# Row maxima lead their scores by 14 beats in place of 12, with their transposes, projections and copies moved to suit

## The diff under test

The lag goes from 4 to 2 beats, in every slot. In `odd_slot` and `even_slot` the transposes of the past maxima and of the second own half go two beats sooner, those of the first own half one beat sooner; what stood in those beats (q, k; ctxT, o; one ffn task) goes one beat later. In the sync list of `odd_slot` the store and load of the past maxima go ahead of the stack of keys and of the store of the output. `first_slots`, `last_slots` and the order of the GpSimd lists stay as they are.

```diff
--- before.py
+++ after.py
@@ -45,7 +45,7 @@
 TILES = QUAD * BEATS
 RING = 3
 SECOND_OLDEST = (57, 59)
-LAG = 4
+LAG = 2
 PBUF = 4
 SLOT = D + 1
 
@@ -149,22 +149,22 @@
 
 def odd_slot(i):
 
-    small = {0: ("xnT", i + 1), 1: ("ctx past 3", i - 2), 3: ("q", i + 1), 4: ("k", i + 1),
-             5: ("max own 1", i), 6: ("ffn y", i), 7: ("rctxT", i - 2), 9: ("gate", i - 2), 12: ("fin", i - 2),
-             13: ("max past 0", i - 1), 14: ("v", i + 1), 15: ("ctx own 0", i)}
+    small = {0: ("xnT", i + 1), 1: ("ctx past 3", i - 2), 3: ("max own 1", i), 4: ("q", i + 1),
+             5: ("k", i + 1), 6: ("ffn y", i), 7: ("rctxT", i - 2), 9: ("gate", i - 2), 11: ("max past 0", i - 1),
+             12: ("fin", i - 2), 14: ("v", i + 1), 15: ("ctx own 0", i)}
     pool = [("rsum", i - 2), ("max own 1", i), ("split q", i + 1), ("split k", i + 1), ("mix", i - 2),
             ("gated", i - 2), ("max past 0", i - 1)]
-    sync = [("load x", i + 2), ("max own 1", i), ("store g", i), ("stack q", i + 1), ("stack k", i + 1),
-            ("store out", i - 2), ("max past 0", i - 1)]
+    sync = [("load x", i + 2), ("max own 1", i), ("store g", i), ("stack q", i + 1), ("max past 0", i - 1),
+            ("stack k", i + 1), ("store out", i - 2)]
     return Slot(("own", i), ("past", i - 1), small, pool, sync)
 
 
 def even_slot(i):
 
-    small = {1: ("ffn gate 0", i + 1), 2: ("ctx own 1", i), 3: ("ctxT", i), 4: ("o", i),
-             5: ("max past 1", i - 1), 6: ("ctx past 0", i - 1), 7: ("rq", i), 8: ("ffn up 0", i + 1),
-             9: ("ffn gate 1", i + 1), 10: ("ctx past 1", i - 1), 11: ("ffn up 1", i + 1),
-             12: ("max own 0", i + 1), 13: ("ffn gate 2", i + 1), 14: ("ctx past 2", i - 1),
+    small = {1: ("ffn gate 0", i + 1), 2: ("ctx own 1", i), 3: ("max past 1", i - 1), 4: ("ctxT", i),
+             5: ("o", i), 6: ("ctx past 0", i - 1), 7: ("rq", i), 8: ("ffn up 0", i + 1),
+             9: ("ffn gate 1", i + 1), 10: ("ctx past 1", i - 1), 11: ("max own 0", i + 1),
+             12: ("ffn up 1", i + 1), 13: ("ffn gate 2", i + 1), 14: ("ctx past 2", i - 1),
              15: ("ffn up 2", i + 1)}
     pool = [("max past 1", i - 1), ("split rq", i), ("max own 0", i + 1), ("xn", i + 2)]
     sync = [("load late", i - 1), ("max past 1", i - 1), ("stack rq", i), ("max own 0", i + 1)]
```

## The program it belongs to

```python
xn = layernorm(x)                                      # x: 16 x 512 x 128
q, k, v = xn @ Wq + bq, xn @ Wk + bk, xn @ Wv + bv     # 16 heads, D = 8
ctx = softmax(q @ k.T / sqrt(8)) @ v                   # "own" attention
o = ctx @ Wo + bo
rq = o @ Wrq + brq
rk, rv = past @ Wrk + brk, past @ Wrv + brv            # two past states, 2 x 256 x 128
r = mean over the two of softmax(rq @ rk.T / sqrt(8)) @ rv   # "past" attention
gate = sigmoid(concat(o, r) @ Wg + bg)
s = o * (1 - gate) + r * gate
h = silu(xn @ w_gate.T / 127) * (xn @ w_up.T / 127)
g = silu(h @ w_down.T / 127)
out = x + s * g
```

## Baseline

| | |
|---|---|
| median of 3 runs | 1782.28 us |
| lowest, highest | 1776.57, 1788.05 us |
| profiled execution, its own time | 1794.66 us |
| its span | 1792.5 us |
| granted TensorE clock, mean over the span | 0.969 |
| TensorE busy | 1572.0 us (88%) |
| VectorE busy | 1467.5 us (82%) |
| ScalarE busy | 1260.9 us (70%) |
| GpSimd busy | 416.9 us (23%) |
| chain that ended last | PE 48%, DVE 26%, issue 8%, DMA 8%, SPq 5%, ACT 3% |

### Its profile

The page is one execution under the profiler, slowest core; times in us unless marked ns, Lnnn a source line. Parts: engine busy times, 40 slices in busy tenths (PEclk is TensorE's granted clock), DMA queues, the critical chain, the costliest instruction groups (busy, mean ns, idle before and its releaser), DMA issues.

```text
span 1792.5 us, 34344 instructions
## 1 busy us (share of the span) xinstructions
PE 1572.0 (88%) x9550; PEld 424.1 (24%) x9550; DVE 1467.5 (82%) x2652; ACT 1260.9 (70%) x2404; POOL 416.9 (23%) x642
## 2 busy tenths in 40 slices
PE   2788889899988999889999899898898999899986
PEld 1121222222222222222222222222222222122221
DVE  3677888988887888878988789796898989789981
ACT  1056778877776777767777677776777877678875
POOL 3021122231311313023231312322031242111210
PEclk9999999999998999989999999999999999999998
DMA  6222121111121211112121021311212121201100
GB/s 128 46 69 62 44 69 34 51 51 49 39 71 41 69 45 48 45 38 82 39 65 43 17 81 39 82 39 33 54 37 81 39 74 46 56 9 50 33 23 26
DMA packets 75872, 91.70 MB, mean 51 GB/s; under 512 B 17536, under 2 KB 66176, under 8 KB 70976
## 3 DMA queue, kind: packets, MB, share of 16 engines
q1 hardware_dynamic: 75680, 89.30, 19.1%
HBM read 55.05 MB, written 30.02 MB: 47 GB/s over the span
## 4 chain that ended last, share of the span: by engine, by line
PE 48%; DVE 26%; issue 8%; DMA 8%; SPq 5%; ACT 3%; DVEq 1%; POOL 0%; ACTq 0%; POOLq 0%
PE CT L775 16%; PE MX L742 15%; DVE top_own L902 12%; DVE top_past L902 7%; DMA top_past_d<-topT_past 3%; SPq L487 3%; PE Z L714 3%; PE Z L716 3%; PE Z L719 2%; PE SC L758 2%; PE Z L628 2%; ACT probs L818 2%; DVE hT L971 1%; DMA stack_rq<-top_past_d 1%; DVE recip L939 1%
## 5 line engine op out<-in xcount | busy, mean ns | idle before, releaser
L818 ACT ACTIVATE probs<-SC 128x512 f32<-128x512 f32 x2048 | 1104.6, 599 | 310.8 <-PE SC L758 300.3
L902 DVE TENSOR_REDUCE top_own<-MX 128x1 f32<-128x512 f32 x1024 | 646.0, 683 | 136.5 <-PE MX L742 131.7
L902 DVE TENSOR_REDUCE top_past<-MX 128x2 f32<-128x512 f32 x1024 | 645.5, 686 | 127.0 <-PE MX L742 121.0
L742 PE MATMUL MX<-stack_k,stack_q 64*128 64x512 bf16 x1024 | 329.8, 399 | 58.8 <-DVE top_own L902 21.4
L758 PE MATMUL SC<-stack_rq,stack_rk 64*128 64x512 bf16 x960 | 309.2, 394 | 25.0 <-DMA stack_rq<-top_past_d 24.8
L758 PE MATMUL SC<-stack_q,stack_k 64*128 64x512 bf16 x1024 | 322.8, 388 | 6.4 <-DMA stack_q<-top_own_d 6.4
L742 PE MATMUL MX<-stack_rk,stack_rq 64*128 64x512 bf16 x960 | 305.8, 393 | 21.2 <-DVE top_past L902 20.2
L775 PE MATMUL CT<-probs,past_values 128*32 128x512 f32 x2048 | 283.7, 619 | 7.3 <-issue 4.5
L775 PE MATMUL CT<-probs,values 128*32 128x512 f32 x2048 | 283.2, 626 | 2.3 <-ACT probs L818 1.8
L742 PEld LDWEIGHTS MX<-stack_k,stack_q 64*128 64x128 bf16 x1024 | 64.6, 94 | 420.3 <-DVE top_own L902 350.6
L742 PEld LDWEIGHTS MX<-stack_rk,stack_rq 64*128 64x128 bf16 x960 | 64.1, 94 | 353.7 <-DVE top_past L902 309.6
(11 more groups left out here) (126 smaller groups left out, 1223.5 us busy)
## 6 DMA issues: line engine op xcount, KB each, us to landing
parts_rq_d<-parts_rq SPq DMA_DIRECT2D x17, 384.0 KB, 2.5
parts_q_d<-parts_q SPq DMA_DIRECT2D x16, 384.0 KB, 2.6
parts_k_d<-parts_k SPq DMA_DIRECT2D x16, 384.0 KB, 4.9
stack_q<-parts_q_d SPq DMA_DIRECT2D x32, 192.0 KB
stack_k<-parts_k_d SPq DMA_DIRECT2D x32, 192.0 KB
stack_rq<-parts_rq_d SPq DMA_DIRECT2D x30, 192.0 KB
x_in<-x SPq DMA_DIRECT2D x16, 256.0 KB, 3.0
stack_q<-parts_q_d SPq DMA_DIRECT2D x32, 128.0 KB
```

Source lines behind the costliest of these rows:

```text
L742: nc.tensor.matmul(MX[BANK[n]][:], qs[row:row + STACK, pos, st * 128:(st + 1) * 128], ks[row:row + STACK, pos, :], start=True, stop=True). ...
L818: nc.scalar.activation(probs[:, beat % PBUF, u, :], SC[BANK[n]][:], ACT.Exp, scale=SCALE).then_inc(exp_done, 1)
L902: nc.vector.tensor_reduce(top[kind][:, half, st, par, :, c], MX[BANK[n]][:].rearrange("p (w k) -> p w k", w=MW[kind]), AX_X, ALU.max, nega ...
```

## Measured

The edit cost 0.51% of the run time.

| | before | after |
|---|---|---|
| median (11 runs each) | 1784.84 us | 1793.32 us |
| lowest to highest | 1776.57 to 1788.71 | 1789.40 to 1795.87 |
| ratio, 95% interval | | 1.0051 (1.0036 to 1.0067) |
| profiled execution, its own time | 1794.66 us | 1789.4 us |
| its span | 1792.5 us | 1787.3 us |

A forecast was written before the change was run, and what follows sets the result against it. No single limit: ScalarE and VectorE are both heavily busy, and TensorE's fixed issue order links them. Gain, split wait, extra beats and start summed to -16 + 7 + 3 + 5 = -1 us: 1,779 us, range 1,762 to 1,798.

The forecast's parts named there:

- of which the rings of three banks should hide half: Transposes in odd slots: TensorE newly waits 1.3 us each for GpSimd's split, 14 us in all; banks hide half, leaving 7.
- the prediction's own sum: Whole kernel: gain after a quarter taken back, split wait, extra beats, earlier starting stacks: -16 + 7 + 3 + 5 = -1 us.
- The gain (16 us after taking off a quarter): Wait ahead of past scores ends in 11 of 16 sequences: 11 x 1.96 = 21 us; other limits take back a quarter.
- The start and the ends (3.4 + 5 us): Two more beats of only maxima and two of only scores cost 3.4 us; starting slots' stacks needed two beats sooner, 5 us.
- The strongest way to the other side (key stack behind the maxima, stalls in every turn): Key stack lands after beat 2 of the next slot, stalling 2 to 3 us for each sequence, giving 1,805 us.
- over 1,100 us: Whole kernel: ScalarE's exponentials and VectorE's row maxima each keep their engine busy for over 1,100 us.

## Looking back

### Why the prediction was wrong

The prediction was 1,779 us against 1,782 before, a small gain; the changed kernel took 1,793.3 against 1,784.8, a small loss. The time lay in the range, the sign was wrong.

**What the measured outcome is made of.** The change joins one large gain with costs that together exceed it. The new order of sync's list (the store and load of the past maxima ahead of the key stack and the output's store), put alone into the kernel before, took 24.8 us off (1757.4 against 1782.2 us). On top of it, the lag of 2 and the moved tasks cost 36 us (1793.3 against 1757.4). That makes 11 us of loss by these medians, and 8.5 us against the runs of before taken with the changed kernel; the medians of before in the three sets of runs are 1782.2, 1784.8 and 1786.8 us, so 3 us are not resolved. The traces say where. The table has moments in us, counted from the first maxima; the store of g, a sequence's feed-forward result, comes once per sequence and marks the progress.

| | before | new order alone | lag alone | changed | changed, split ahead |
|---|---|---|---|---|---|
| store of the fourth sequence's g | 340.9 | 338.9 | 354.0 | 350.9 | 353.1 |
| store of the fourteenth sequence's g | 1404.9 | 1366.4 | 1414.4 | 1401.6 | 1388.4 |
| last store of an output | 1743.0 | 1705.6 | 1751.8 | 1739.7 | 1725.0 |

The executions of before and of the lag alone are 10 and 4 us over their medians, and what lies ahead of the fourth g differs by up to 3 us between kernels that start alike. Between the new order alone and the changed kernel, 12.0 us arise ahead of the fourth g, 23.2 us in the ten sequences of the loop and none behind it.

The main cause of the slower time is TensorE's new wait for GpSimd's split of the past maxima, 17.0 us in 11 waits. With the split put ahead of GpSimd's product for the gated output, and nothing else changed, the waits vanished, the ten sequences took 1035.3 in place of 1050.7 us, and the kernel took 1776.2 in place of 1793.3 us, faster than before (ratio 0.9943, 0.9924 to 0.9962). The second cost, the 12 us at the start, is the lag's: the lag of 2 alone in the kernel before made the start 13.1 us longer and the whole 12.0 us (1798.8 against 1786.8). The remaining 8 us are 0.7 us in each sequence of the loop; whether lag or moved tasks bring them was not separated.

**The step that failed: "of which the rings of three banks should hide half".** The prediction found this wait, its place and its length: 1.3 us per odd slot, 14 us in all, against 1.55 and 17.0 us measured. It then counted 7 us. The runs showed that 1.4 us of each 1.59 us were lost, 15 us in the traces and 17 us in the medians. A slot has 16 beats of four tiles, and the wait stands at beat 11. Value products of beat 12 started 9.0 us after the gate's matmul with the wait and 7.6 without it, and the same 1.4 us were still there in beat 11 of the next slot. The traces have the reason. Without the wait VectorE took twelve row maxima there in one row without a gap (7.67 us). With it the row broke for 1.14 and 0.24 us, 1.38 in all: VectorE took the tiles nearly as soon as they were written, so the banks bridged only 0.2 us of the pause, and its full row left it no idle time to catch up in. With 17 us in place of the 7, the prediction's own sum would have been +9 us, close to the 8.5 measured. That closeness is partly luck: the gain was too small by 9 us, and the other costs were too small by about as much.

**The gain (16 us after taking off a quarter).** Too small, and mostly for the wrong reason. I gave it to transposes two beats sooner and named the output's store, now behind, only beside it; the order of sync's list alone brought 24.8 us with the transposes where they were. In the loop of the kernel before the loads back could be issued only 4.8 to 5.7 us after the store of the maxima, which went out 0.65 us after the 256 KB store of the output and behind the 768 KB of the key stack; with maxima first it was 2.56 us. In the trace of before each wait was worth more than its length, too: 1.96 us in the list, 2.6 us in the distance to beat 0 of the next slot (22.0 against 19.4), with TensorE's next products at the lower clock level, 1.93 us in place of 1.06. The Trainium skill (DMA: Bandwidth & Descriptors, "Latency and other measured facts") says that a transfer's fixed cost grows with the load on memory. The trace agrees in kind: the same 24 KB store let the loads go after 2.56 us alone and after 5.45 us beside the large copies, though whether the load on memory or the place in the queue did it is not shown.

**The start and the ends (3.4 + 5 us).** The size was near, the place was not. From the first maxima to GpSimd's split of the third sequence's queries it took 96.5 in place of 91.7 us, 4.8 us more, with two more beats of maxima alone in it. The pause ahead of that sequence's maxima grew from 4.29 to 10.61 us, 6.3 where I allowed 5. At the fourth g the changed kernel was 10.0 us behind before. The end cost nothing: 338.1 us from the fourteenth g to the last output in both. The 0.7 us in each sequence of the loop had no term. Not foreseen either: the pause at the head of each loop turn went from 4.1 to 6.0 us in the mean. It was worth little, as a sequence with a head took 7.6 us more than its neighbours at lag 4 (new order alone) and 7.8 us more at lag 2 (split ahead of the product). The Trainium skill (Runtime: NRT & Kernel Launch, "Instruction fetch mechanics") says that a taken branch to a page not held makes the engine wait for its instructions. The trace agrees that a pause stands at each of the four jumps back, one turn (212 us) apart. That the loop's position explains its growth was tried and not found: 128 instructions more ahead of the loop left it at 5.8 to 6.0 us.

**The strongest way to the other side (key stack behind the maxima, stalls in every turn).** It did not happen. Issued behind the maxima, the store of the keys let the stack go after 2.6 us (939.01 and 941.63) where it had taken 4.6 (929.31 and 933.90), and the maxima of the next slot did not wait. With the past maxima one beat later, at beat 12, six waits of 0.2 to 0.8 us for the key stack appeared behind the starting slots: the margin is under a beat.

**One reading of the rows.** The prediction's "over 1,100 us" for VectorE's row maxima does not stand in the row that it names, which has those of the own stages alone, 646.0 us; with the 645.5 us of the past stages it is 1,291.

### What to carry to other kernels

Where one engine feeds the others in fixed order and the next engine takes each tile nearly as soon as it is written and then has no idle time to catch up in, count a new wait nearly in full: here three banks bridged 0.2 us of 1.6. Before making a result earlier by rebuilding the schedule, look at what stands ahead of its copies in the same queue: here a change of order in one list gave 25 us, and the rebuilt schedule lost 36 us on top of it. When a task moves up, check every list that it stands in, not only that of the engine that waits: the transposes moved up by two beats and the split that feeds them kept its place behind the product.

### What the runs showed of the hardware

In the kernel before, each of the ten waits of TensorE ahead of the past scores in the loop, 1.3 to 2.9 us long, was followed by value products at the lower clock level. With the lag alone, of ten such waits of 1.6 to 2.8 us four were not, among them two of 2.3 us. Nor was any of the 11 waits at the transposes, 1.05 and ten times 1.59 us (the products behind them took 1.06 us). So the length of a wait did not decide it in these traces. The mean granted clock is 0.969 and 0.973 in the two traces with past waits in the loop (before, lag alone), 0.980 to 0.985 in the six without.

A store of 24 KB and the wait for its landing took 2.55 to 2.58 us with no large copies ahead, 4.8 to 5.7 us behind a 256 KB store and the key stack's loads from the same queue, and 4.71 us behind a stack's loads without the 256 KB store.

The pauses at the head of a loop turn (4.1 us at lag 4, 6.0 at lag 2) did not depend on 128 instructions more or less ahead of the loop. What made them longer is not settled, and the longer ones cost 0.2 us more per turn. In both kernels some microseconds at the lower clock level followed (mean granted clock 0.50 in 1004:1008 before and in 1004:1008 after).
